# Keeping the scan state in PSUM: a Mamba-2 style block beside a top-2 mixture of experts

## The chip, the cores and the metric

The kernel runs on all 8 cores of one Trainium2 chip. Each core computes one of the 8 batch rows (2048 tokens of 1024 features) with its own copy of the weights, and no core waits for another. The time is that of the slowest core, in microseconds of device time. Engines are called TensorE (PE), VectorE (DVE), ScalarE (ACT), GpSimd (POOL) and SyncE (SP, which here only issues DMAs).

## The reference, cut to what matters

```python
xn = layernorm(x)
# selective scan, 32 heads of 64, state of 128 per head element
z, xBC, dt = split(xn @ in_proj_w)
xBC = silu(causal_conv4(xBC) + conv_b)
x_part, B, C = split(xBC)
dt = softplus(dt + dt_bias)
for t in range(L):                                   # lax.scan
    state = state * exp(A * dt[t]) + (x[t] * dt[t]) outer B[t]
    y[t]  = state . C[t]
y = y + x_part * D
g = y * silu(z)
g = g * rsqrt(mean(g ** 2) + eps) * norm_w
attn = g @ out_proj_w
# experts: top 2 of 8 by gate, softmax of the two logits
ffn = sum_e w[e] * (xn @ expert_w[e].T)
out = x + attn + ffn
```

## The kernel before

The kernel has three stages. In the first (to about 330 us) the normed tokens are transposed, and the projections, the convolution and the routing are computed; `x`, gated as SiLU of `z` and the tokens go out to DRAM (`sxd`, `szd`, `xnd`). In the second, 39 slots of 128 gathered tokens go through one expert each: TensorE transposes a slot (L1014), ScalarE copies it out (L1276), 16 matmuls of 128x512 follow (L1034), VectorE scales the result with the routing weight (`slot_out`, L1578) and SP stores it to `ysd`. These results alternate between the two halves of the PSUM tensor `PA`.

The third stage, the scan, is what the change rewrites. The 2048 tokens are 16 chunks of 128. For each chunk c:

- `x_transpose` (L1005) turns the chunk's x, loaded back as `XF`, into `PT`, and ScalarE copies it to `SX` (`sx_out`, L1287). VectorE makes `DTX` = x times dt (`decay_x`, L1589) and `XD` = x times D (`skip_x`, L1596).
- `p_half` adds the chunk's contribution to the old state in PSUM: an identity matmul puts the bf16 state `S` into `PA` (L1074), a second one adds B times `DTX` (L1079). VectorE multiplies by the chunk's decay and writes the next bf16 `S` (`state_new`, L1603). All this is done in two halves of 1024 columns, both through the left half of `PA`.
- `y_half` makes the chunk's rows in the right half of `PA`: C times old state (L1098) plus the chunk's own part `GT` times `DTX` (L1104). ScalarE copies a half to `YB` (`y_out`, L1306), VectorE decays it (`decay_y`, L1611), adds `XD` (L1618) and multiplies with silu(z) into `GG` (`gating`, L1624).
- ScalarE squares and sums `GG` (`square`, L1318); GpSimd makes the RMS factor from it (L797, L800). TensorE transposes `GG` (`y_transpose`, L1116), ScalarE copies it to `GTT` (`yt_out`, L1313), and 32 matmuls make the output projection in `PZ` (`out_proj`, L1138).
- VectorE adds `PZ` times the RMS factor to the input tokens `XC` (`residual`, L1632), then the experts' sum `U` (`expert_sum`, L1641), and SP stores it. `U` is made by two indirect DMAs of GpSimd's queue: `fetch_first` (L778) gathers each token's first expert row from `ysd`, `add_second` (L786) adds the second. Both need the last slot to have been stored.

The order is written out by hand for each engine, and each engine runs its list in order, stopping at every semaphore wait. `PT` is used as two half-buffers in turn (a `Ring`), and each new use waits for the copy-out of the one before the last. Before, the ring covers the stages up to the slots; in the scan `PT` has two fixed halves. The loops of the scan are skewed: while TensorE makes chunk c's state and rows, it makes the projection of chunk c-1, and VectorE adds the residual of chunk c-2.

## Time and profile before

| | us |
|---|---|
| median of 3 runs | 651.37 (648.86 to 755.98) |
| the profiled execution | 649.3 |
| its span on the slowest core (core 2) | 647.6 |
| spans of the 8 cores | 639.6 to 647.6 |
| PE busy | 605.2 (93%) |
| DVE busy | 428.7 (66%) |
| ACT busy | 356.6 (55%) |
| POOL busy | 171.7 (27%) |

The span runs from the first to the last instruction of a core; what lies around it is 1.7 us. One of the three runs (755.98) stands far from the other two. The busy shares are means over the three stages, so they say little about one of them: the last stage, from about 445 us on, has to be read by itself, from the rows of its timeline. In a timeline row the first number is the start, the second the time from the first start to the last end of the merged instructions; a matmul row's end contains the way through the array, so the distance between the starts of two rows is what TensorE needs.

### The profile page before, as it was taken

How to read it: one execution, taken by the hardware profiler on the slowest of the kernel's cores; microseconds unless marked ns; L12 is line 12 of the kernel's file. 1: busy time of each engine (PE TensorE's matmuls, PEld its weight loads, DVE VectorE, ACT ScalarE, POOL GpSimd, SP SyncE). 2: the span in 40 equal slices, each digit the busy share in tenths (PEclk: the TensorE clock that was granted, in tenths of full speed). 3: DMA queues.
4: the chain of work that ended last, by engine and by line, in shares of the span. 5: the costliest groups of instructions: out<-in, count | busy, mean ns of one | idle time of the engine just before them, and what ended most of it. 6: DMA issues, size and time to landing. Idle time of an engine off the chain costs nothing.

```text
span 647.6 us, 12052 instructions; the slowest of 8 cores (639.6 to 647.6 us)
## 1 busy us (share of the span) xinstructions
PE 605.2 (93%) x3679; PEld 312.2 (48%) x3742; DVE 428.7 (66%) x468; ACT 356.6 (55%) x442; POOL 171.7 (27%) x263
## 2 busy tenths in 40 slices
PE   1799999789899999989999999997899999999997
PEld 1764444334354444445555555553455555555543
DVE  3692777667999976723333333337689899888884
ACT  3465666729666676744555333323566666666652
POOL 4376222202212032112222222211532232232230
PEclk9999999979999999999999999999899999999999
DMA  8979999999999769848888463484977678586453
GB/s 194 298 233 191 166 215 201 210 193 204 200 184 199 169 113 197 214 144 255 266 260 266 149 188 118 125 169 141 278 225 215 188 226 253 167 245 195 136 164 108
DMA packets 70077, 127.28 MB, mean 197 GB/s; under 512 B 6976, under 2 KB 29760, under 8 KB 70016
## 3 DMA queue, kind: packets, MB, share of 16 engines
q0 software_dynamic: 21584, 46.49, 41.7%
q1 hardware_dynamic: 48432, 80.00, 37.3%
q8 instruction: 35, 0.57, 0.3%
q14 instruction: 26, 0.21, 0.1%
HBM read 112.66 MB, written 39.58 MB: 235 GB/s over the span
## 4 chain that ended last, share of the span: by engine, by line
PE 74%; DMA 9%; issue 5%; DVE 4%; ACT 4%; POOL 2%; DVEq 1%; SPq 0%; ACTq 0%; POOLq 0%
PE PA L1034 21%; PE PZ L1138 17%; PE PA L845 11%; PE PZ L868 8%; DMA szd<-ZST 7%; PE PT L1014 3%; DMA WZ<-wz 2%; DVE ACC L1355 2%; PE PT L1005 2%; PE PA L1104 2%; PE PA L1098 2%; PE PT L1116 2%; PE PA L1079 2%; PE PA L1074 2%; PE PZ L879 1%
## 5 line engine op out<-in xcount | busy, mean ns | idle before, releaser
L1355 DVE SCALAR_TENSOR_TENSOR ACC<-XB,CF,ACC 128x1024 f32<-128x1024 bf16 x108 | 138.1, 1284 | 49.1 <-ACT ACC L1193 42.9
L1034 PE MATMUL PA<-WE,XTT 128*128 x605 | 138.1, 379 | 1.4 <-issue 0.5
L845 PE MATMUL PA<-XN,WT 128*128 128x512 bf16 x562 | 130.6, 383 | 1.7 <-ACT ACC L1193 1.0
L1578 DVE TENSOR_SCALAR YST<-PA,WSL 128x1024 bf16<-128x1024 f32 x39 | 50.1, 1284 | 111.3 <-PE PA L1034 107.0
L868 PE MATMUL PZ<-WZ,XN 128*128 128x512 bf16 x474 | 112.9, 382 | 10.0 <-ACT ZST L1214 9.6
L1138 PE MATMUL PZ<-WOUT,GTT 128*128 128x512 bf16 x496 | 114.8, 380 | 2.0 <-ACT GTT L1313 1.1
L1034 PEld LDWEIGHTS PA<-WE,XTT 128*128 128x128 bf16 x624 | 59.6, 98 | 65.0 <-issue 0.5
L845 PEld LDWEIGHTS PA<-XN,WT 128*128 128x128 bf16 x576 | 56.8, 99 | 70.2 <-issue 5.3
L1276 ACT COPY XTT<-PT 128x1024 bf16<-128x1024 bf16 x39 | 39.4, 1011 | 90.3 <-PE PT L1014 90.3
L1138 PEld LDWEIGHTS PZ<-WOUT,GTT 128*128 128x128 bf16 x512 | 49.6, 98 | 59.1 <-issue 2.7
L868 PEld LDWEIGHTS PZ<-WZ,XN 128*128 128x128 bf16 x480 | 45.8, 98 | 65.0 <-issue 13.0
L698 POOL DMA_INDIRECT XST<-xnd,IDX x39 | 37.2, 955 | 123.6 <-PE PT L1014 102.8
L1306 ACT CAST YB<-PA 128x1024 bf16<-128x1024 f32 x32 | 32.4, 1011 | 46.1 <-PE PA L1104 46.1
L668 POOL DMA_DIRECT2D WE<-we x64 | 34.2, 540 | 82.6 <-PE PA L845 58.9
L1203 ACT ACTIVATE SXF<-ACC 128x1024 bf16<-128x1024 f32 x32 | 33.9, 1060 | 21.5 <-DVE ACC L1355 21.4
L1214 ACT ACTIVATE ZST<-PZ 128x512 bf16<-128x512 f32 x54 | 31.4, 593 | 25.1 <-DMA szd<-ZST 14.6
L1287 ACT COPY SX<-PT 128x1024 bf16<-128x1024 bf16 x32 | 31.0, 1016 | 25.6 <-PE PT L1005 23.2
L1603 DVE TENSOR_TENSOR S<-PA,WST 128x1024 bf16<-128x1024 f32 x30 | 36.7, 1223 | 12.3 <-PE PA L1079 12.3
L1193 ACT ACTIVATE ACC<-PA,CF 128x1024 f32<-128x1024 f32 x36 | 43.8, 1218 | 0.0
L1190 ACT CAST XB<-PA 128x1024 bf16<-128x1024 f32 x36 | 36.5, 1014 | 0.0
L1318 ACT ACTIVATE SQJ<-GG 128x2048 bf16<-128x2048 bf16 x16 | 30.7, 1921 | 6.9 <-DVE GG L1624 6.9
L1313 ACT COPY GTT<-PT 128x1024 bf16<-128x1024 bf16 x32 | 32.5, 1018 | 1.2 <-PE PT L1116 1.2
(156 smaller groups left out, 662.0 us busy)
## 6 DMA issues: line engine op xcount, KB each, us to landing
WE<-we POOLq DMA_DIRECT2D x64, 256.0 KB
ysd<-YST SPq DMA_DIRECT2D x39, 256.0 KB
XR<-x SPq DMA_DIRECT2D x16, 512.0 KB, 22.6
sxd<-SXF SPq DMA_DIRECT2D x32, 256.0 KB, 8.7
WOS<-wo SPq DMA_DIRECT2D x16, 512.0 KB
XF<-sxd SPq DMA_DIRECT2D x32, 256.0 KB
SZ<-szd SPq DMA_DIRECT2D x16, 512.0 KB, 7.1
XC<-x SPq DMA_DIRECT2D x16, 512.0 KB, 4.8
```

Source lines behind the costliest of these rows:

```text
L668: e.dma_start(out=WE[k][:, i * D:(i + 1) * D], in_=d["we"][i][:, k * D:(k + 1) * D]).then_inc(we_ld, 16)
L698: e.indirect_dma_start(out=XST[s % 3][:], out_offset=None, in_=xnd, in_offset=bass.IndirectOffsetOnAxis(ap=IDX[:, s:s + 1], axis=0)).then_ ...
L845: li = e.matmul(PA[:, (n % 2) * 1024 + j * 512: (n % 2) * 1024 + (j + 1) * 512], WT[b][:, k * 128:(k + 1) * 128], XN[:, k * L + half * D + ...
L868: li = e.matmul(z_bank(u), XN[:, k * L + c * 128:k * L + (c + 1) * 128], rhs, start=(k == 0), stop=(k == NK - 1))
L1034: li = e.matmul(PA[:, (s % 2) * 1024 + j * 512: (s % 2) * 1024 + (j + 1) * 512], XTT[s % 2][:, k * 128:(k + 1) * 128], WE[k][:, bass.ds(fi ...
L1138: li = e.matmul(PZ[:, j * 512:(j + 1) * 512], GTT[c % 2][:, k * 128:(k + 1) * 128], WOUT[:, k * D + j * 512: k * D + (j + 1) * 512], start ...
L1190: e.copy(XB[b][:, 4:1028], ps).then_inc(xb_ev, 1)
L1193: e.activation(ACC[b][:], ps, AF.Identity, scale=CF[:, C_CW + ft * 4:C_CW + ft * 4 + 1], bias=CF[:, C_CB + ft:C_CB + ft + 1]).then_inc(acc ...
L1276: e.copy(XTT[s % 2][:], tpb(("slot", s), True)).then_inc(st_ev, 1)
L1355: li = e.scalar_tensor_tensor(ACC[b][:], XB[b][:, 4 - t:1028 - t], CF[:, C_CW + ft * 4 + t:C_CW + ft * 4 + t + 1], ACC[b][:], ALU.mult, AL ...
L1578: e.tensor_scalar(YST[s % 2][:], PA[:, (s % 2) * 1024:(s % 2 + 1) * 1024], WSL[:, s:s + 1], None, ALU.mult).then_inc(e_ev, 1)
L1603: e.tensor_tensor(v3(S[(c + 1) % 2][:, sl], 32), v3(PA[:, 0:1024], 32), mid(WST[:, c * NH:(c + 1) * NH], 32, NH), ALU.mult).then_inc(s_new, 1)
```

## The change

The state is no longer rebuilt each chunk. It stays in `PA`, all 2048 columns of f32. `state_half(c, h)` adds B times `DTX` onto it (no identity matmul), VectorE multiplies it by the decay in place (`state_decay`, PSUM to PSUM), and ScalarE copies it to the bf16 `S` (`state_out`). Chunk 0 takes the halves in the order 1, 0.

The rows move out of `PA`: `y_quarter` makes them 512 columns at a time in the ring of `PT`, ScalarE copies the quarters into `YG`, and the decay, the skip and the gating work in place there. `XD` has one buffer. The transposes of x and of the gated rows also go through the ring.

`PZ`'s two halves are projected one after the other (`out_proj(c, j, k0, k1)`), in pieces between the other work, and `residual` has two halves. VectorE adds the experts' sum first and the residual second; GpSimd's gathers are issued one chunk further ahead. VectorE waits for `add_second(c-1)` in iteration c, where it waited in iteration c+1.

Chunk 0 is moved into the slots: its rows are made after the transposes of slots 33 to 36, its decay, skip and gating on VectorE after slots 34 to 36, its transpose before the last slot's matmuls. The loads that it needs (`SZ`, then `XC`) go out on SP among the last slots. The buffers are placed in the rooms of experts that are no longer needed.

```diff
+Y_AFTER = [33, 34, 35, 36]
...
+    r.add(("yt", 0))
+    r.add(("yt", 1))
+    r.add(("xt", 4))
+    r.add(("xt", 5))
+    for c in range(1, NCH):
+        for q in range(4):
+            r.add(("y", 4 * c + q))
+        if c + 2 < NCH:
+            r.add(("xt", 2 * (c + 2)))
+            r.add(("xt", 2 * (c + 2) + 1))
+        r.add(("yt", 2 * c))
+        r.add(("yt", 2 * c + 1))
...
+def state_at(c, h):
+
+    return 2 * c + halves(c).index(h) + 1
...
+            def state_half(c, h):
+
+                e.wait_ge(dtx, c + 1)
+                if c == 0:
+                    if h == 1:
+                        e.wait_ge(bt_ev, 2)
+                    e.wait_ge(e_ev, NSLOT - h)
+                else:
+                    e.wait_ge(s_ev, state_at(c - 1, h))
+                for j in range(2):
+                    o_ = h * 1024 + j * 512
+                    li = e.matmul(PA[:, o_:o_ + 512],
+                                  BTM[:, c * 128:(c + 1) * 128],
+                                  DTX[c % 2][:, o_:o_ + 512],
+                                  start=(c == 0), stop=True,
+                                  skip_group_check=True)
+                li.then_inc(p_mm, 1)
+
+            def y_quarter(c, q):
+                e.wait_ge(dtx, c + 1)
+                if c == 0:
+                    e.wait_ge(g_ev, 4)
+                else:
+                    e.wait_ge(s_ev, state_at(c - 1, q // 2))
+                tp_wait(e, ("y", 4 * c + q))
+                dst = tpb(("y", 4 * c + q))
+                sl = slice(q * 512, (q + 1) * 512)
+                if c > 0:
+                    e.matmul(dst, CFM[:, c * 128:(c + 1) * 128],
+                             S[c % 2][:, sl], start=True, stop=False)
+                e.matmul(dst, GT[:, c * 128:(c + 1) * 128],
+                         DTX[c % 2][:, sl], start=(c == 0), stop=True
+                         ).then_inc(y_mm, 1)
...
+            def out_proj(c, j, k0, k1):
+
+                if c == 0 and j == 0 and k0 == 0:
+                    e.wait_ge(z_ev, NZU)
+                    e.wait_ge(wo_cast, 16)
+                if c >= 1 and k0 == 0:
+                    e.wait_ge(o_ev, 2 * c - 1 + j)
...
+            state_half(0, 1)
+            out_proj(0, 0, 0, 8)
+            state_half(0, 0)
+            out_proj(0, 0, 8, 16)
+            x_transpose(2, 0)
+            x_transpose(2, 1)
+            for c in range(1, NCH):
+                if c < NCH - 1:
+                    state_half(c, 0)
+                    state_half(c, 1)
+                y_quarter(c, 0)
+                y_quarter(c, 1)
+                if c == 1:
+                    out_proj(0, 1, 0, 4)
                 else:
...
+                    out_proj(c - 1, 0, 0, 8)
+                y_quarter(c, 2)
+                y_quarter(c, 3)
...
+                    out_proj(c - 1, 0, 8, 16)
+                if c + 2 < NCH:
+                    x_transpose(c + 2, 0)
+                    x_transpose(c + 2, 1)
+                if c > 1:
+                    out_proj(c - 1, 1, 0, 12)
+                y_transpose(c)
+                out_proj(c - 1, 1, 12, 16)
...
+            for c in range(1, NCH):
+                y_out(c, 0)
+                y_out(c, 1)
+                if c < NCH - 1:
+                    state_out(c, 0)
+                y_out(c, 2)
+                y_out(c, 3)
+                if c < NCH - 1:
+                    state_out(c, 1)
                 if c + 2 < NCH:
                     sx_out(c + 2, 0)
                     sx_out(c + 2, 1)
...
+                square(c)
+                yt_out(c, 0)
+                yt_out(c, 1)
...
+            def state_decay(c, h):
+                e.wait_ge(p_mm, state_at(c, h))
+                sl = v3(PA[:, h * 1024:(h + 1) * 1024], 32)
+                e.tensor_tensor(sl, sl,
                                 mid(WST[:, c * NH:(c + 1) * NH], 32, NH),
-                                ALU.mult).then_inc(s_new, 1)
+                                ALU.mult).then_inc(s_dec, 1)
...
+            for c in range(1, NCH):
+                if c >= 2:
+                    residual(c - 2, 1)
                 if c < NCH - 1:
...
+                    state_decay(c, 0)
+                    state_decay(c, 1)
+                decay_y(c, 0)
+                decay_y(c, 1)
+                add_skip(c)
+                gating(c)
+                if c + 1 < NCH:
+                    decay_x(c + 1)
                     skip_x(c + 1)
...
+                expert_sum(c - 1)
+                residual(c - 1, 0)
```

One period of the scan on TensorE (chunk 2's), before: `CB` is the identity, `BTM` is B, `CFM` is C, `S_...` the bf16 state.

```order
L1074 MATMUL PA<-S_202,CB 128x512 x2
L1079 MATMUL PA<-DTX_186,BTM 128x512 x2
L1098 MATMUL PA<-S_202,CFM 128x512 x2
L1104 MATMUL PA<-DTX_186,GT 128x512 x2
L1116 MATMUL PT<-CB,GG_209 128x128 x16
L1074 MATMUL PA<-S_202,CB 128x512 x2
```

And now the whole period:

```order
L1092 MATMUL PA<-DTX_186,BTM 128x512 x4
L1109 MATMUL PT<-S_201,CFM 128x512
L1111 MATMUL PT<-DTX_186,GT 128x512
...
L1137 MATMUL PZ<-WOUT,GTT_207 128x512 x8
...
L1137 MATMUL PZ<-WOUT,GTT_207 128x512 x8
L1038 MATMUL PT<-CB,XF_179 128x128 x16
L1137 MATMUL PZ<-WOUT,GTT_207 128x512 x12
L1122 MATMUL PT<-CB,YG_203 128x128 x16
L1137 MATMUL PZ<-WOUT,GTT_207 128x512 x4
```

The four identity matmuls of a period are gone; the transposes of the gated rows come late, with only four matmuls of the projection behind them.

On VectorE, one period (chunk 2's), before:

```order
L1603 TENSOR_TENSOR S_203<-PA,WST 128x1024 [waits p_mm]
L1632 SCALAR_TENSOR_TENSOR XC_190<-PZ,RMS,XC_190 128x1024 [waits rms,xc_ld0,o_mm]
L1611 TENSOR_TENSOR T_205<-YB_204,EC 128x1024 [waits yb_ev]
L1603 TENSOR_TENSOR S_203<-PA,WST 128x1024 [waits p_mm]
L1611 TENSOR_TENSOR T_205<-YB_204,EC 128x1024 [waits yb_ev]
L1618 TENSOR_TENSOR T_206<-T_205,XD_188 128x2048
L1624 TENSOR_TENSOR GG_208<-T_206,SZ_185 128x2048 [waits sz_ld2,ssq,yt_tr]
```

And now, with the end of chunk 1's iteration ahead of it (the wait for the gathers of chunk 0, `y2_add0`, stands there):

```order
L1672 TENSOR_TENSOR XC_189<-U_195,XC_189 128x1024 [waits xc_ld0,y2_add0]
L1682 SCALAR_TENSOR_TENSOR XC_189<-PZ,RMS,XC_189 128x512 [waits rms,o_mm]
L1682 SCALAR_TENSOR_TENSOR XC_189<-PZ,RMS,XC_189 128x512 [waits o_mm]
L1645 TENSOR_TENSOR PA<-PA,WST 128x1024 [waits p_mm] x2
L1652 TENSOR_TENSOR YG_203<-YG_203,EC 128x1024 [waits yb_ev] x2
L1659 TENSOR_TENSOR YG_203<-YG_203,XD_188 128x2048
L1666 TENSOR_TENSOR YG_203<-YG_203,SZ_185 128x2048 [waits sz_ld2]
```

The state's decay is in place in `PA`, and the experts' sum stands ahead of the two halves of the residual.

SP's queue among the last slots, now (before, `SZ` and `XC` came only after the last `ysd`):

```order
L607 DMA XF_178<-sxd 128x4x256 [waits x_tr]
L621 DMA SZ_183<-szd 128x2048 [waits e_mm]
L591 DMA ysd<-YST_172 128x1024 [waits e_ev]
L607 DMA XF_178<-sxd 128x4x256
L591 DMA ysd<-YST_173 128x1024 [waits e_ev]
L607 DMA XF_178<-sxd 128x4x256
L621 DMA SZ_184<-szd 128x2048
...
L627 DMA XC_189<-x 128x1024
L591 DMA ysd<-YST_172 128x1024 [waits e_ev]
L627 DMA XC_190<-x 128x1024
```

Four loads of 512 KB now stand ahead of stores of the slots' results.

## Rows read from the trace of the kernel before

**Rows 1.** Spans and granted clock of the cores: the slowest.

```profile
core 2: 647.6 us, clock 0.992
```

**Rows 2.** Windows, one period: length, busy PE, PEld, DVE, ACT, POOL, clock, DMA share, GB/s.

```profile
520.75:532.90 12.15, 12.05 (x80) 6.49 (x80) 10.87 (x10) 7.68 (x8) 3.52 (x5) 1.00 0.72 198
```

**Rows 3.** Timeline, TensorE, one period of the scan: start, length, instruction, [idle before].

```profile
528.62 0.59 PE L1074 MATMUL PA<-S,CB 128*128 128x512 bf16 x2
...
536.42 1.06 PE L1005 MATMUL PT<-CB,XF 128*128 128x128 bf16 x16
537.31 3.62 PE L1138 MATMUL PZ<-WOUT,GTT 128*128 128x512 bf16 x15
...
540.77 0.59 PE L1074 MATMUL PA<-S,CB 128*128 128x512 bf16 x2
```

**Rows 4.** Timeline, VectorE, the same period.

```profile
529.75 1.22 DVE L1603 TENSOR_TENSOR S<-PA,WST 128x1024 bf16<-128x1024 f32 x1 [0.61 <-PE PA L1079]
...
534.39 0.69 DVE L1611 TENSOR_TENSOR T<-YB,EC 128x1024 bf16<-128x1024 bf16 x1
535.17 1.22 DVE L1618 TENSOR_TENSOR T<-T,XD 128x2048 bf16<-128x2048 bf16 x1
536.47 1.23 DVE L1624 TENSOR_TENSOR GG<-T,SZ 128x2048 bf16<-128x2048 bf16 x1
537.61 1.22 DVE L1589 TENSOR_TENSOR DTX<-SX,DTER 128x2048 bf16<-128x2048 bf16 x1
538.75 1.22 DVE L1596 TENSOR_TENSOR XD<-SX,DVB 128x2048 bf16<-128x2048 bf16 x1
```

**Rows 5.** Timeline, ScalarE, the same period.

```profile
533.28 1.01 ACT L1306 CAST YB<-PA 128x1024 bf16<-128x1024 f32 x1 [0.69 <-PE PA L1104]
534.18 1.02 ACT L1313 COPY GTT<-PT 128x1024 bf16<-128x1024 bf16 x1
537.18 1.93 ACT L1287 COPY SX<-PT 128x1024 bf16<-128x1024 bf16 x2 [1.97 <-PE PT L1005]
```

**Rows 6.** Costliest groups: shapes, count | busy us, mean ns of one | idle before.

```profile
L1214 ACT ACTIVATE ZST<-PZ 128x512 bf16<-128x512 f32 x54 | 31.4, 593 | 25.1 <-DMA szd<-ZST 14.6
...
L1318 ACT ACTIVATE SQJ<-GG 128x2048 bf16<-128x2048 bf16 x16 | 30.7, 1921 | 6.9 <-DVE GG L1624 6.9
...
L1652 DVE SCALAR_TENSOR_TENSOR XC<-PZ,RMS,XC 128x512 f32<-128x512 f32 x2 | 1.5, 751 | 4.4 <-PE PZ L1138 4.4
```

**Rows 7.** Timeline from the last slots into the scan.

```profile
435.46 1.28 DVE L1578 TENSOR_SCALAR YST<-PA,WSL 128x1024 bf16<-128x1024 f32 x1 [4.30 <-DMA ysd<-YST]
...
437.78 7.07 PE L1034 MATMUL PA<-WE,XTT 128*128 x32
...
445.03 1.28 DVE L1578 TENSOR_SCALAR YST<-PA,WSL 128x1024 bf16<-128x1024 f32 x1 [1.04 <-PE PA L1034]
...
454.51 1.05 PE L1116 MATMUL PT<-CB,GG 128*128 128x128 bf16 x16 [1.83 <-DVE GG L1624]
```

**Rows 8.** Timeline, GpSimd: the first gather from `ysd` and the first adding one.

```profile
449.31 0.94 POOL L778 DMA_INDIRECT U<-ysd,PU  x1 [21.37 <-DMA ysd<-YST]
...
460.20 1.63 POOL L786 DMA_INDIRECT U<-ysd,PU  x1 [8.71 <-DMA U<-ysd,PU]
```

**Rows 9.** The tile `U`, DMAs issued in 445:460 and 460:461, to landing.

```profile
DMA to landing us min/median/max: 10.1/10.9/11.6
...
DMA to landing us min/median/max: 7.8/7.8/7.8
```

**Rows 10.** Windows at the start of the scan, columns as in rows 2.

```profile
456.00:460.00 4.00, 3.10 (x8) 1.29 (x10) 2.45 (x3) 2.17 (x4) 0.00 (x0) 0.63 1.02 284
460.00:464.00 4.00, 4.00 (x25) 1.98 (x24) 2.68 (x3) 1.93 (x2) 3.38 (x4) 0.94 1.00 314
```

**Rows 11.** Timeline, the end.

```profile
637.25 7.07 PE L1138 MATMUL PZ<-WOUT,GTT 128*128 128x512 bf16 x31 [1.15 <-ACT GTT L1313]
...
644.43 0.75 DVE L1652 SCALAR_TENSOR_TENSOR XC<-PZ,RMS,XC 128x512 f32<-128x512 f32 x1 [2.70 <-PE PZ L1138]
```

More of the change, by code:

```diff
@@ L375, in build_nc @@
         SXO = [WZO + 8192, WZO + 12288]
-        w = WEO
+        early = [room(k, 0) for k in range(NK)]
+        free = [[room(k, 2), room(k, 0) + 16384] for k in range(NK)]
         def rooms(name, n, cols, dt, first=()):
-            nonlocal w
             size = cols * (4 if dt == F32 else 2)
@@ L384, in rooms @@
                 if i < len(first):
-                    made.append(at("%s%d" % (name, i), cols, dt, first[i]))
+                    off = first[i]
                 else:
-                    made.append(at("%s%d" % (name, i), cols, dt, w))
-                    w += size
+                    stretch = next(f for f in free if f[0] + size <= f[1])
+                    off = stretch[0]
+                    stretch[0] += size
+                made.append(at("%s%d" % (name, i), cols, dt, off))
             return made
@@ new lines, in y_transpose @@
+            def y_transpose(c):
+                e.wait_ge(gate, c + 1)
+                for h in range(2):
+                    tp_wait(e, ("yt", 2 * c + h))
+                    dst = tpb(("yt", 2 * c + h), True)
+                    for j in range(8):
+                        k = h * 8 + j
+                        li = e.transpose(dst[:, j * 128:(j + 1) * 128],
+                                         YG[c % 2][:, k * 128:(k + 1) * 128],
+                                         ident)
+                    li.then_inc(yt_tr, 1)
@@ new lines, in out_proj @@
+            def out_proj(c, j, k0, k1):
[4 more added lines that the diff above has]
+                    e.wait_ge(o_ev, 2 * c - 1 + j)
+                for k in range(k0, k1):
+                    if k % 8 == 0 and j == 0:
+                        e.wait_ge(yt_ev, 2 * c + k // 8 + 1)
+                    li = e.matmul(PZ[:, j * 512:(j + 1) * 512],
+                                  GTT[c % 2][:, k * 128:(k + 1) * 128],
+                                  WOUT[:, k * D + j * 512:
+                                       k * D + (j + 1) * 512],
+                                  start=(k == 0), stop=(k == 15))
+                if k1 == 16:
+                    li.then_inc(o_mm, 1)
@@ L1061, in prog_tensor @@
                         x_transpose(i // 2, i % 2)
+                    if s + 1 in Y_AFTER:
+                        y_quarter(0, Y_AFTER.index(s + 1))
+                else:
+                    y_transpose(0)
                 slot_expert(s)
[L1064 to L1083 removed]
@@ L1612, in decay_y, with add_skip @@
+                e.tensor_tensor(sl, sl,
                                 mid(EC[:, c * NH:(c + 1) * NH], 32, NH),
-                                ALU.mult).then_inc(t1, 1)
+                                ALU.mult)
+            def add_skip(c):
+                g = YG[c % 2][:]
+                e.drain()
+                e.tensor_tensor(g, g, XD[:], ALU.add)
             def gating(c):
                 b = c % 3
+                g = YG[c % 2][:]
+                e.wait_ge(sz_ld[b], 16 * (c // 3 + 1))
@@ L1662, in prog_vector @@
                 slot_out(s)
+                if s == 30:
+                    decay_x(0)
+                if s == 33:
+                    skip_x(0)
+                if s == 34:
+                    decay_y(0, 0)
                 if s == 35:
-                    decay_x(0)
+                    decay_y(0, 1)
+                    add_skip(0)
+                if s == 36:
+                    gating(0)
                 if s == 37:
                     decay_x(1)
-            skip_x(0)
-            for c in range(NCH + 2):
-                if c < NCH - 1:
-                    state_new(c, 0)
-                if 2 <= c <= NCH:
-                    residual(c - 2)
-                if c < NCH:
-                    decay_y(c, 0)
-                if c < NCH - 1:
-                    state_new(c, 1)
-                if c < NCH:
-                    decay_y(c, 1)
-                    gating(c)
-                if 2 <= c + 1 < NCH:
+                    skip_x(1)
+            state_decay(0, 1)
+            state_decay(0, 0)
+            for c in range(1, NCH):
+                if c >= 2:
+                    residual(c - 2, 1)
+                if c < NCH - 1:
+                    state_decay(c, 0)
[5 more added lines that the diff above has]
+                if c + 1 < NCH:
                     decay_x(c + 1)
-                if c + 1 < NCH:
                     skip_x(c + 1)
-                if 2 <= c <= NCH:
-                    expert_sum(c - 2)
-                if c == NCH:
-                    expert_sum(NCH - 1)
-                if c == NCH + 1:
-                    last_residual()
+                expert_sum(c - 1)
+                residual(c - 1, 0)
+            expert_sum(NCH - 1)
+            residual(NCH - 2, 1)
+            residual(NCH - 1, 0)
+            residual(NCH - 1, 1)
         with nc.Block() as blk:
```

305 lines of the change are left out of this document (99 added, 206 removed).

## The prediction, made before the changed kernel ran

> **What bounds the kernel now.** First the spans of the cores: the slowest needs 647.6 us at a clock of 0.992 [rows 1], so the clock takes little from it. Then the windows of the scan. In a period of 12.15 us TensorE is busy for 12.05, VectorE for 10.87, ScalarE for 7.68, and DMA has room [rows 2]. The timeline says what that busy TensorE does: from one identity matmul to the next chunk's are 12.15 us, 16 matmuls of 128x512 need 3.46 (0.216 each), 16 transposes 0.89 [rows 3]. 48 matmuls and 32 transposes are 12.15: no hole is left. VectorE waits 0.61 us for TensorE in it [rows 4]. So the scan is bound by TensorE, with VectorE close behind. Only its start and end have holes: the last expert matmul has left TensorE at 437.78 + 32 x 0.216 = 444.7 and the first transposes of gated rows wait for VectorE until 454.5 [rows 7]; from 456 to 460 the granted clock is 0.63, between its two levels of 1.2 and 2.4 GHz, then 0.94 for 4 us [rows 10], a loss of 1.5 + 0.2 = 1.7 us; at the end 1.15 us go by until `GTT` is there [rows 11].
>
> I count from t = 0 at 444.7. The last matmul has left at about 644.2, 0.3 ahead of the residual that waits for it [rows 11]: t = 199.5. What follows it (residual half, store) stays.
>
> **What the engines must do in a new period.** TensorE loses 4 of 48 matmuls: 12.15 - 4 x 0.216 = 11.29 us.
>
> VectorE, from start to start [rows 4]: 1.14 us for 1024 columns f32 or 2048 bf16, 1.30 where a drain stands behind it, 0.78 for `decay_y` with a drain. Without one its 0.69 becomes 0.60, and a residual half of 0.75 [rows 6] becomes 0.68. A period now has two decays of the state (2.28), two of rows (1.38), the skip (1.30), gating (1.14), `decay_x` and a drain (1.30), `skip_x` (1.14), the experts' sum and a drain (1.30), two residual halves (1.36): 11.20.
>
> The decay from PSUM to PSUM is nowhere in this trace. Below it is bounded by the one that reads PSUM and writes SBUF, 1.22 us [rows 4]; nothing in the rows is quicker for 1024 f32 columns, so I exclude a gain. Above by reading and writing one after the other, 2.45. I take 1.22: the scaling of a slot, another form out of PSUM, needs 1.28 [rows 7], so the form moves this little.
>
> ScalarE: 1024 columns every 0.90 [rows 5]. A quarter of 512 is bounded by the SiLU's 0.59 us [rows 6], from start to start 0.48, and by a whole copy's 0.90; I take 0.59, the same size out of PSUM. Four quarters 1.92, two state copies 1.80 (new), four other copies 3.64, the square 1.92 [rows 6]: 9.3 us.
>
> **The new loop.** The three lists are tied. In iteration c the second quarter-pair of ScalarE stands behind `state_out(c,0)`, that waits for VectorE's `state_decay(c,0)`, and VectorE's `decay_y(c,1)` waits for the fourth quarter. From decay to decay: 1.22, hand-over 0.1, state copy 0.90, quarters 0.48 + 0.59, hand-over 0.1, `decay_y` 0.78, skip 1.30, gating 1.14, `decay_x` 1.30, `skip_x` 1.14, experts' sum 1.30, residual halves 1.36. Sum 11.7 us. Meanwhile VectorE has only the other decay and 0.60 to do and is idle for 0.5. TensorE's 11.29 fits in. Another ring: the x transposes, two `SX` copies, the square and two `GTT` copies on ScalarE, then quarter 1 of the next chunk (the PSUM ring waits for the second `GTT` copy), eight matmuls, two quarters, eight matmuls, transposes: about 11.4. So I expect 11.7 per chunk against 12.15, VectorE the bound. From chunk 2 to 15 that is 13 x 11.7 = 152.1.
>
> **The start.** Chunk 0's rows and transposes go into the slots: 4 x 0.216 + 0.89 = 1.75 us more of TensorE there. `SZ` goes out ahead of stores that VectorE already waits for (4.30 us until 435.46 [rows 7]); TensorE was then a slot ahead and did not stop. I put 0.3 on it (0 to 3).
>
> Behind the last slot: eight matmuls, `state_half(0,0)` left by 2.6, decay by 4.1, state copy 5.1, two `SX` copies 6.9, the square 8.8, chunk 1's four quarters with a state copy between 11.7, then VectorE's `decay_y`, skip, gating, `decay_x`, `skip_x`: it comes to the experts' sum of chunk 0 at 17.5. TensorE stands for some 4 us before `y_transpose(1)`, since only four matmuls of chunk 0's projection are left behind it.
>
> Now the moved sum must wait for the gathers. The last slot is scaled from 445.03 to 446.3 [rows 7]; the first gather is issued at 449.31, when it is stored, that is t = 4.6, and nothing in the change makes that earlier; the adding one is issued 10.9 later [rows 8] and lands after 7.8 [rows 9]: t = 23.3. Before, VectorE asked for it much later. So VectorE waits 5.8 us, with the residual that frees `PZ` behind it, and TensorE's projection of chunk 1 behind that. The second residual half then starts at 23.3 + 1.30 + 0.68 = 25.3, and TensorE has had two holes: I put the same 1.7 us of low clock on it as before [rows 10] (0 to 3.4).
>
> **The end.** From that point of chunk 15, at 25.3 + 152.1 = 177.4: TensorE starts 0.2 later, the quarters are ready 2.8, copied 3.7, gated 7.1; the square and the first copy add 3.0 with hand-overs, 32 matmuls 6.9: 17.2 us, t = 194.6.
>
> **Sum.** 194.6 + 1.75 + 0.3 + 1.7 = 198.4 against 199.5: 1.1 us less. From the profiled 649.3: **648 us**. The median of the three runs, 651.37, lies 2 above it, within the spread of the two that agree (648.9 and 651.4). What 13 x 0.45 us and the shorter start give, the gathers, the slots and the clock take back.
>
> **Rivals.**
>
> *A, the gathers come in time.* `XF`, `SZ` and `XC` loads were in flight at the first gather; now `SZ` and `XC` of two chunks have been loaded, but `XF` goes out 2 us earlier. With the gathers before 17.5, no 5.8 and no second hole: 648.2 - 5.8 - 1.7 = 641. For it: later gathers land in 7.8 [rows 9]. Against it: the first took 10.9 with the same two megabytes of `XF` beside it. The Trainium skill, DMA: Bandwidth & Descriptors, section SWDGE vs HWDGE vs iDMA, says that a DMA engine takes its queues in turn, software-made and hardware-made descriptors coming through different ones. By that rule the gathers get half of the 284 GB/s [rows 10], an estimate of 3.7 us for two of 256 KB, and A holds; the trace, with 10.9 us, does not agree.
>
> *B, TensorE stays the bound.* The loop has slack that I don't see (shorter drains, quicker quarters), the period is 11.29, and A holds too: 13 x 0.41 = 5.3 less, 635. For it: VectorE's own sum is below 11.29. Against it: the chain through ScalarE.
>
> *C, the quarters don't come cheap.* A 512-column copy costs 0.9 like a whole one: both it and the one behind it are in the loop, +0.8, or the ring of `PT`, now shared by four kinds of tile, stops TensorE. Period 12.1 to 12.5: 654 to 658. The change then doesn't do what it says, shorten the period.
>
> *D, slower: the decay in place.* If PSUM to PSUM takes 2.45 us, VectorE's sum is 11.20 + 2 x 1.23 = 13.7 and the period with it: 13 x 2.0 = 26 more, 674. It makes the kernel over 2% slower from a period of 12.8, which is decays of 1.95 us each. Nothing but the missing row speaks for it.
>
> **Numbers.** Forecast 0.48 (own range 643 to 654, by the bounds of gathers, clock and slots), A 0.22, B 0.13, C 0.10, D 0.07. Faster by over 2% (below 636.3, about what a measurement of this kernel can tell from no change) is B and a little of A: 0.15. Slower (above 662.3) is D: 0.07. Within: 0.78. The range 636 to 658 leaves out D and most of B.
>
> **What would show it.** Period in the timeline: 11.7, with VectorE idle some 0.5 before `decay_y` and released by ScalarE; 11.29 without holes on TensorE is B. `state_decay` of 1.22. Quarter copies of 0.59. At chunk 0's experts' sum a VectorE wait of about 6 us released by a DMA; in A none. A hole of 4 us ahead of TensorE's `y_transpose(1)`. No growth of slots 33 to 38 beyond 2 us. It is wrong if the gathers land elsewhere than t = 23, or if an instruction that I price by its neighbour is off by 0.1 or more, since the loop takes it 13 times.

## The result, and the profile after

| us | before | changed |
|---|---|---|
| median | 650.12 (4 runs) | 657.15 (4 runs, 653.54 to 658.46) |
| ratio to before, 95% interval | | 1.0101 [1.006, 1.0142] |
| profiled execution | 649.3 | 657.7 |
| its span on the slowest core | 647.6 (core 2) | 656.1 (core 6) |
| spans of the 8 cores | 639.6 to 647.6 | 636.9 to 656.1 |

The changed kernel is 1% slower, where 0.2% less was forecast. In some executions of these kernels the cores of one die show a far lower granted clock and the time is longer (755.98 us in the kernel before): the ratios leave these out, the medians do not, and e9_rms below, with two such executions of four, is given as the mean of the other two (640.31 and 641.96) without a ratio. The cores of one execution now lie 19 us apart:

```profile
core 3: 636.9 us, clock 0.997
...
core 6: 656.1 us, clock 0.986
```

Two cuts of the trace make this readable. One is the **slots' part**, from the start of the first expert matmul to the start of the last; the other is the **scan's part**, from there to the end. Means over the cores, with their range, here and below from the one profiled execution of each kernel:

| us | slots' part | scan's part | one period |
|---|---|---|---|
| before | 155.1 (154.7 to 156.3) | 202.4 (201.5 to 203.2) | 12.15 |
| changed | 161.2 (157.1 to 165.2) | 199.8 (195.2 to 203.1) | 11.77 |

Thirteen periods give back 4.9 us. The slots take 6.1 us more, and on the slowest cores the scan's part is no shorter than it was. The profiled execution of the kernel before was a quick one: the mean of its eight spans is 642.6 us, where the 72 executions that the experiments' ratios use have 643.0 to 648.0, in the mean 645.5. The changed kernel has 648.1 in the profiled execution and 648.1 to 648.4 in all four. So part of what these tables show as lost can lie between two executions and not between the two kernels.

**One period** of the changed kernel, first the window (columns as in [rows 2]), then VectorE's timeline:

```profile
553.59:565.36 11.77, 11.60 (x78) 5.96 (x76) 10.91 (x12) 9.82 (x13) 4.26 (x5) 1.00 0.80 226
```

```profile
553.59 2.35 DVE L1645 TENSOR_TENSOR PA<-PA,WST 128x1024 f32<-128x1024 f32 x2
555.85 0.68 DVE L1652 TENSOR_TENSOR YG<-YG,EC 128x1024 bf16<-128x1024 bf16 x1
556.99 0.69 DVE L1652 TENSOR_TENSOR YG<-YG,EC 128x1024 bf16<-128x1024 bf16 x1 [0.46 <-ACT YG L1320]
```

VectorE has one wait in it, 0.46 us, for ScalarE's fourth quarter. This is the loop that was forecast at 11.7. The groups of the page price its two unknown instructions (shapes, count | busy, mean ns | idle before):

```profile
L1320 ACT CAST YG<-PT 128x512 bf16<-128x512 f32 x64 | 36.1, 593 | 7.3 <-PE PT L1111 6.6
L1645 DVE TENSOR_TENSOR PA<-PA,WST 128x1024 f32<-128x1024 f32 x30 | 35.4, 1224 | 2.0 <-PE PA L1092 1.9
```

**The last slots** of core 6 are where the time went. VectorE, then TensorE, in the timeline:

```profile
436.71 1.28 DVE L1619 TENSOR_SCALAR YST<-PA,WSL 128x1024 bf16<-128x1024 f32 x1 [6.86 <-DMA ysd<-YST]
...
443.11 1.28 DVE L1619 TENSOR_SCALAR YST<-PA,WSL 128x1024 bf16<-128x1024 f32 x1 [4.52 <-DMA ysd<-YST]
```

```profile
436.47 0.61 PE L1047 MATMUL PT<-CB,XST 128*128 128x128 bf16 x8 [1.18 <-DMA XST<-xnd,IDX]
...
438.96 5.39 PE L1067 MATMUL PA<-WE,XTT 128*128 x16 [1.88 <-ACT XTT L1306]
```

Before, VectorE had one such wait here, of 4.30 us on core 2, and TensorE was far enough ahead not to notice [rows 7]. Now there are two, TensorE runs out of work, its gathered slot rows (`XST`) are late as well, and the 16 matmuls that come next take 5.39 us in place of 3.62, since the granted clock has fallen (window columns as in [rows 2]):

```profile
436.00:440.00 4.00, 1.65 (x13) 1.03 (x14) 1.88 (x2) 1.01 (x1) 0.00 (x0) 1.00 1.07 133
440.00:444.00 4.00, 4.00 (x13) 1.45 (x12) 0.89 (x1) 0.00 (x0) 0.00 (x0) 0.57 0.80 251
```

**The start of the scan** on core 6, VectorE, TensorE and GpSimd:

```profile
478.60 1.23 DVE L1672 TENSOR_TENSOR XC<-U,XC 128x1024 f32<-128x1024 bf16 x1 [7.45 <-DMA U<-ysd,PU]
```

```profile
480.99 3.57 PE L1137 MATMUL PZ<-WOUT,GTT 128*128 128x512 bf16 x8 [7.65 <-DVE XC L1682]
```

```profile
458.44 0.94 POOL L817 DMA_INDIRECT U<-ysd,PU  x1 [29.23 <-DMA ysd<-YST]
...
469.84 1.63 POOL L825 DMA_INDIRECT U<-ysd,PU  x1 [9.21 <-DMA U<-ysd,PU]
471.77 1.00 POOL L817 DMA_INDIRECT U<-ysd,PU  x1 [0.30 <-issue]
473.08 1.55 POOL L825 DMA_INDIRECT U<-ysd,PU  x1 [0.30 <-issue]
474.70 0.24 POOL L838 TENSOR_SCALAR RMS<-SS 128x1 f32<-128x1 f32 x1
```

The experts' sum of chunk 0 waits 7.45 us for the adding gather. TensorE stands for 7.65 us and then does 8 matmuls in 3.57 us at half clock. Over the cores that wait is 1.2 to 7.5 us, and the scan's part goes with it: 195.2 us on core 3 (1.2), 202.8 on core 6. The last row matters later: the RMS factor of chunk 0 stands behind five gathers in GpSimd's queue, the four shown and one at 459.7 that the list leaves out.

### The profile page after: what moved, and what is told of

It reads as the page before. It is cut to its first block, busy times and chain, and to the rows that moved or that the text cites. A ratio compares the mean times of both kernels' runs of the same rounds, so it can differ in the third digit from the quotient of the medians.

```text
span 656.1 us, 12353 instructions; the slowest of 8 cores (636.9 to 656.1 us)
## 1 busy us (share of the span) xinstructions
PE 604.3 (92%) x3686; PEld 304.8 (46%) x3686; DVE 430.2 (66%) x483; ACT 388.9 (59%) x504; POOL 179.8 (27%) x263
## 4 chain that ended last, share of the span: by engine, by line
PE 75%; DMA 13%; issue 4%; DVE 2%; POOL 2%; ACT 2%; SPq 1%; DVEq 1%; ACTq 0%; POOLq 0%
PE PA L1067 18%; PE PZ L1137 16%; PE PA L886 15%; PE PZ L909 11%; DMA szd<-ZST 4%; DMA U<-ysd,PU 3%; PE PT L1047 2%; DMA WZ<-wz 2%; PE PT L1122 2%; PE PT L1109 2%; PE PT L1038 2%; DMA XST<-xnd,IDX 2%; PE PT L1111 2%; PE PA L1092 2%; DVE ACC L1396 1%
## 5 line engine op out<-in xcount | busy, mean ns | idle before, releaser
L1067 PE MATMUL PA<-WE,XTT 128*128 x624 | 143.1, 382 | 2.7 <-ACT XTT L1306 1.9
L1137 PE MATMUL PZ<-WOUT,GTT 128*128 128x512 bf16 x512 | 121.9, 383 | 10.0 <-DVE XC L1682 7.6
L1137 PEld LDWEIGHTS PZ<-WOUT,GTT 128*128 128x128 bf16 x512 | 48.2, 98 | 68.5 <-issue 18.6
L1334 ACT CAST S<-PA 128x1024 bf16<-128x1024 f32 x30 | 30.9, 1029 | 25.9 <-DVE PA L1645 25.9
L1320 ACT CAST YG<-PT 128x512 bf16<-128x512 f32 x64 | 36.1, 593 | 7.3 <-PE PT L1111 6.6
L1645 DVE TENSOR_TENSOR PA<-PA,WST 128x1024 f32<-128x1024 f32 x30 | 35.4, 1224 | 2.0 <-PE PA L1092 1.9
L1338 ACT ACTIVATE SQJ<-YG 128x2048 bf16<-128x2048 bf16 x16 | 30.6, 1912 | 7.8 <-DVE YG L1666 6.5
```

The source lines that it names most:

```text
L1067: li = e.matmul(PA[:, (s % 2) * 1024 + j * 512: (s % 2) * 1024 + (j + 1) * 512], XTT[s % 2][:, k * 128:(k + 1) * 128], WE[k][:, bass.ds(fi ...
L1137: li = e.matmul(PZ[:, j * 512:(j + 1) * 512], GTT[c % 2][:, k * 128:(k + 1) * 128], WOUT[:, k * D + j * 512: k * D + (j + 1) * 512], start ...
L1320: e.copy(YG[c % 2][:, q * 512:(q + 1) * 512], tpb(("y", 4 * c + q))).then_inc(yb_ev, 1)
L1645: e.tensor_tensor(sl, sl, mid(WST[:, c * NH:(c + 1) * NH], 32, NH), ALU.mult).then_inc(s_dec, 1)
```

## The experiments

The theory: the scan's gain is real; it is lost again in chunk 0's sum, which waits for its rows, and in the slots, because loads for the scan stand ahead of the slots' stores in SP's queue. The rivals: the wait at the start only changes its place when it is taken away; the work added to the slots is itself too much for an engine. The expectations name theories by letters, each stated where it comes up. Each ratio is to the kernel before, run beside it on the same chip.

| run | median us | ratio [95% interval] | slots' part | scan's part | period |
|---|---|---|---|---|---|
| e1_xf_early | 655.66 | 1.0089 [1.0056, 1.0122] | 159.3 | 201.0 | 11.77 |
| e2_loads_late | 654.00 | 1.0055 [1.0028, 1.0082] | 158.3 | 201.7 | 11.77 |
| e3_sum_late | 654.59 | 1.0060 [1.0037, 1.0082] | 160.6 | 197.9 | 11.95 |
| e4_copy_last | 655.39 | 1.0070 [1.0047, 1.0093] | 160.8 | 200.6 | 11.68 |
| e5_sum0_late | 654.30 | 1.0038 [1.0011, 1.0065] | 161.2 | 198.2 | 11.77 |
| e6_order | 653.82 | 1.0032 [1.0007, 1.0057] | 161.0 | 198.3 | 11.49 |
| e7_light | 655.73 | 1.0045 [1.0015, 1.0074] | 160.0 | 202.0 | 11.77 |
| e8_all | 648.66 | 0.9971 [0.9945, 0.9996] | 158.1 | 195.4 | 11.49 |
| e11_sum0_rms | 648.87 | 0.9980 [0.9960, 1.0000] | 160.9 | 194.9 | 11.77 |
| e9_rms | (641.1) | none | 159.0 | 190.9 | 11.49 |
| e10_defer | 642.29 | 0.9882 [0.9842, 0.9923] | 158.9 | 190.9 | 11.49 |
| e12_three | 642.36 | 0.9865 [0.9837, 0.9893] | 159.0 | 191.0 | 11.49 |

### e1_xf_early: the second pair of x, four slots earlier

```diff
-XT_AFTER = [25, 27, 29, 31]
+XT_AFTER = [25, 26, 27, 28]
...
-                if 32 <= s < 36:
-                    pair_x(1, s - 32)
+                if 28 <= s < 32:
+                    pair_x(1, s - 28)
```

> The changed kernel, but the second pair of x chunks is transposed and loaded four slots earlier (its four loads beside slots 28 to 31, not 32 to 35), so that the small-packet loads no longer stand among the SZ and XC loads. Theory L (the loads among the last slots hold up the stores of slot results, VectorE waits for a store, TensorE stops): on the slowest cores the slot stage, from the first to the last expert matmul, is 165 us now and goes to about 157 to 160; the time falls from 657 to about 650 to 653. Rival W (the work of chunk 0 itself, put into the slots, costs the 8 us): the slot stage stays at about 165 and the time at 657.

Slots 159.3 in place of 161.2, and 161.2 on the slowest core in place of 165.2: some 2 us of the slots' loss, near what the theory asked. But the scan's part is 1.2 longer, with the same loads beside the gathers as before this edit, and the time shows no net gain that the intervals tell.

### e2_loads_late: SZ and XC behind the last store

```diff
-                if s == 34:
-                    chunk_z(1)
-                if s == 36:
-                    chunk_res(0)
-                if s == 37:
-                    chunk_res(1)
```

(issued behind the last slot's store instead)

> The changed kernel, but only the first SZ load stays among the slots; the second SZ and both XC loads are issued behind the last store. Theory L: three of the four extra loads are gone from there, of which the one ahead of slot 34's store is on the way of the first long wait; slot stage about 158 to 160 on the slowest cores, against 165, and the time about 651 to 653. Rival W: slot stage 165, time 657. Theory G (the moved experts' sum waits for the gathers) adds: more loads now stand beside the first gathers, so they land no earlier than 23 to 26 us behind the last expert matmul, and VectorE's wait there stays 5 to 8 us.

The slots fall by 2.9 us on the mean, to 158.3, so the loads are a part of the slots' loss. The same loads then run beside the gathers and the scan's part grows by 1.9. How much of that is their doing is less clear: chunk 0's sum starts 24.0 us behind the last expert matmul on the mean, 22.4 in the changed kernel, but 23.4 in e1_xf_early and 23.5 in e4_copy_last, which leave the loads beside the gathers as they were. That the loads' cost moves from the slots to the gathers fits these numbers and is not shown by them.

### e3_sum_late: every experts' sum one chunk later

```diff
-                expert_sum(c - 1)
+                if c >= 2:
+                    expert_sum(c - 2)
                 residual(c - 1, 0)
```

> The changed kernel, but VectorE adds the experts' sum one chunk later, behind the residual, as before the change; the wait for the gathers of chunk 0 moves from iteration 1 to iteration 2. Theory G: the VectorE wait of 7.4 us for a DMA at chunk 0's sum and TensorE's hole of 7.6 us behind it go, and with them most of the stretch at low clock; time from 657 to about 649 to 651. Rival H (the scan's start is slow for other reasons, the chain of square, copies and gating, and the wait only lies over it): the hole only gets shorter by 2 us or less, time 655 or more. The slot stage stays at 165 on the slowest cores in either.

The wait for the rows is gone and the scan's part is 1.9 shorter, although the drain that the sum now needs is paid in each period: 11.95 in place of 11.77, some 2.3 us over 13. The time, 654.59, lies between G's 649 to 651 and H's 655. That the gain is not larger points to something else that holds the start.

### e4_copy_last: quarters ahead of the state copies on ScalarE

```diff
                 y_out(c, 0)
                 y_out(c, 1)
-                if c < NCH - 1:
-                    state_out(c, 0)
                 y_out(c, 2)
                 y_out(c, 3)
                 if c < NCH - 1:
+                    state_out(c, 0)
                     state_out(c, 1)
```

> The changed kernel, but ScalarE copies all four quarters of a chunk's rows before the two state copies. Theory P (the period of 11.77 us is the ring VectorE decay, ScalarE state copy, third and fourth quarter, VectorE decay of rows; VectorE itself needs 11.2 to 11.3): the wait of 0.46 us before the second decay of rows shrinks or goes and the period is 11.3 to 11.5; 13 periods give 3.5 to 6 us, time about 652 to 653. Rival V (VectorE's own work is the bound and the wait is only slack before something else): period 11.7 or more, time 657.

The period falls by only 0.09, to V's "11.7 or more" within 0.02, though for another reason than V's. A second ring stands right behind the first; VectorE still waits for a quarter:

```profile
563.49 0.69 DVE L1651 TENSOR_TENSOR YG<-YG,EC 128x1024 bf16<-128x1024 bf16 x1 [0.37 <-ACT YG L1320]
```

Read backwards on TensorE's list: quarters 2 and 3 stand behind eight matmuls of the projection, and these wait for the first residual half, which VectorE does last in the iteration.

### e6_order: both rings opened

e4_copy_last, and on VectorE:

```diff
                     decay_x(c + 1)
-                    skip_x(c + 1)
                 expert_sum(c - 1)
                 residual(c - 1, 0)
+                if c + 1 < NCH:
+                    skip_x(c + 1)
```

> Two orders inside a period are changed, no work is: ScalarE copies the four quarters of rows before the two copies of the state, and VectorE does the next chunk's skip product behind the first residual half in place of ahead of it, so that the rows' PSUM half comes free sooner. Theory R (the period of 11.77 us is set by rings of hand-overs, through the state copies and through the residual half that frees the PSUM tile of the quarters, not by the busy time of one engine): the period falls to 11.3 to 11.45, and with 13 periods the time by about 4.5 us, to 651 to 653. Rival V (VectorE's own work with its hand-overs fills the period): it stays at 11.69 to 11.77 and the time at 655 to 657. Slots and the first sum's wait stay as in the changed kernel.

```profile
560.00:571.49 11.49, 11.45 (x80) 6.03 (x77) 10.92 (x12) 9.62 (x13) 4.39 (x4) 1.00 0.79 228
```

The period is 11.49, 0.28 less from two orders and no work removed, just above the range given; so is the time, 653.82. TensorE is now busy in 11.45 of it, and VectorE's wait for the fourth quarter has shrunk from 0.46 us to 0.17. Theory R holds: orders, not busy time, set the 11.77. What the second order gives without the first was not run.

### e5_sum0_late: chunk 0's sum alone, one iteration later

```diff
-                expert_sum(c - 1)
+                if c == 2:
+                    expert_sum(0)
+                if c >= 2:
+                    expert_sum(c - 1)
```

> Only chunk 0's experts' sum moves on VectorE: from iteration 1 of the scan to iteration 2, behind chunk 0's first residual half, with one drain; loads, slots and period stay. Theory G (the start of the scan is lost to the sum's wait for its gathered rows): that wait of 1.2 to 7.5 us and TensorE's hole of 7.6 us ahead of chunk 1's projection go, the time from the last expert matmul to the end falls from 199.8 us (mean over the cores of the changed kernel) to about 195, the whole to 651 to 653 us. Rival H (the gathers or ScalarE stop something else a few us later, so the wait only changes its place): that stretch stays at 199 or more and the time at 655 to 658. The period is 11.77 us in both, and the slots' part of the loss (about 4 us above what their extra matmuls need) is left.

Scan's part 198.2: neither 195 nor 199. VectorE no longer waits for rows, yet the residual that comes next waits on every core, 1.1 to 4.05 us, for the RMS factor, which GpSimd computes behind its gathers:

```profile
464.81 1.63 POOL L827 DMA_INDIRECT U<-ysd,PU  x1 [8.18 <-DMA U<-ysd,PU]
466.74 1.52 POOL L819 DMA_INDIRECT U<-ysd,PU  x1 [0.30 <-issue]
468.57 1.55 POOL L827 DMA_INDIRECT U<-ysd,PU  x1 [0.30 <-issue]
470.19 0.24 POOL L840 TENSOR_SCALAR RMS<-SS 128x1 f32<-128x1 f32 x1
```

So H is right in its form (the wait changes its place), with a cause that can be taken away. This became theory Q.

### e11_sum0_rms: the RMS factor ahead of the adding gathers

e5_sum0_late, and on GpSimd:

```diff
             fetch_first(0)
             fetch_first(1)
-            add_second(0)
-            fetch_first(2)
-            add_second(1)
             for c in range(NCH):
                 ...
+                if c == 0:
+                    add_second(0)
+                if c + 2 < NCH:
+                    fetch_first(c + 2)
+                if c + 1 < NCH:
+                    add_second(c + 1)
```

> As e5_sum0_late, and on GpSimd chunk 0's RMS factor (two small operations) is computed ahead of the adding gather of chunk 0 in place of behind three more gathers; every gather of later chunks moves one place back. Theory Q (in e5_sum0_late VectorE's wait for the rows went, but the first residual half then waited for the RMS factor, which stands behind the same gathers in GpSimd's queue, so that only a part came back): VectorE's wait ahead of the first residual half falls from 4 to 8 us to under 1, and the time from the last expert matmul to the end falls to 192 to 194 us on all cores, from 195.0 to 200.1 in e5_sum0_late; the time is 649 to 651. Rival S (what the gathers delay there is the loop's start, whatever waits for them, or a later chunk's sum waits in its place): the stretch stays at 195 to 200 and the time at 653 to 655. Slots and period as in the changed kernel (11.77 us).

```profile
467.72 1.41 DVE L1687 SCALAR_TENSOR_TENSOR XC<-PZ,RMS,XC 128x512 f32<-128x512 f32 x2 [0.16 <-issue]
```

The wait is gone on every core, and with it the spread: 194.5 to 195.6 where the changed kernel had 195.2 to 203.1. That is above the 192 to 194 expected: the second period, in which two sums and a drain now stand, takes 13.9 to 14.8 us. The time is 648.87, 8 us under the changed kernel's median, by two edits that touch only the order of the first chunk's work. Q is shown, S refuted.

### e7_light: e1_xf_early and e2_loads_late together

> Among the last slots only chunk 0's loads are left: SZ and XC of chunk 1, and XC of chunk 0, go out behind the last slot's store, and the second pair of XF loads four slots earlier; work and order of the engines stay. Theory L (the slots are 161.2 us in place of 155.1 because loads of the scan stand ahead of the slots' stores in the queue): the time from the first to the last expert matmul falls to about 157 on all cores, which is 155.1 plus the 1.75 of the added matmuls and transposes, and the whole to 652 to 654 us. Rival W (it is the added work itself, on ScalarE, TensorE or VectorE, that delays the slots): it stays at 159 to 161 and the time at 654 to 657.

The mean is 160.0, the worst core 166.4, and VectorE waits longer than ever for a store there, with one `SZ` load and the megabyte of `XF` left among the last slots:

```profile
440.86 1.28 DVE L1616 TENSOR_SCALAR YST<-PA,WSL 128x1024 bf16<-128x1024 f32 x1 [11.47 <-DMA ysd<-YST]
```

L as stated (157 on all cores) falls, and slots and time lie in the ranges that W gave; what speaks against W's cause is in the table of idle times below. What can be said of the loads comes from all kernels together. The six with the slots of the changed kernel (it, e3, e4, e5, e6, e11) have 160.6 to 161.2, mean 161.0; the six that keep one of the four loads (e2, e7, e8, e9, e10, e12) 158.1 to 160.0, mean 158.9. That is 2.1 us less. But all of these except e2 also have `XF` four slots earlier, and e1_xf_early, with that alone and all four loads, is at 159.3. Taking three loads out gives 2.9 us, moving `XF` 1.9, and both together 2.0 on the mean of five kernels.

### e8_all, e9_rms, e10_defer: the parts together

e8_all is e7_light, e5_sum0_late and e6_order in one:

> All of it together: the lighter loads among the slots, chunk 0's sum one iteration later, quarters ahead of the state copies, skip product behind the residual half. If the three theories hold and add, the slots need 157 to 158 us, the stretch from the last expert matmul to the end 190 to 192, and the time is 640 to 645 us, faster than before the change by 1 to 1.5%. If only the period's part holds: 651. If the parts stand in each other's way (the sum's wait returns because the later loads delay the gathers): 646 to 650.

Faster than before by 0.3%, and 4 to 9 us behind the 640 to 645 of parts that add. It is in the range given for parts that stand in each other's way, but not by the wait named there. VectorE's timeline showed why, and was the reason for e11_sum0_rms and the two that follow:

```profile
472.74 0.75 DVE L1684 SCALAR_TENSOR_TENSOR XC<-PZ,RMS,XC 128x512 f32<-128x512 f32 x1 [8.06 <-POOL RMS L840]
```

e9_rms adds the GpSimd edit above:

> e8_all with the RMS factor of chunk 0 ahead of the adding gathers on GpSimd. Theory Q: VectorE's wait of 4.0 to 8.1 us ahead of chunk 0's first residual half goes, the time from the last expert matmul to the end is 189 to 190 us on every core, in place of 192.9 to 197.9, and TensorE is not left idle there for 5.5 us; with slots of 158 the time is 641 to 645. Rival S: the stretch stays at 193 to 198 and the time at 647 to 649.

190.7 to 191.8 on the eight cores, where e8_all had 192.9 to 197.9. Q holds here as well.

e10_defer adds one line on SP, ahead of the third pair of x:

```diff
             chunk_z(2)
+            e.wait_ge(y1_ld[0], 16)
             for j in range(4):
                 pair_x(2, j)
```

> e9_rms, and SyncE holds the second megabyte and more of loads back (XF of the third pair and all behind it) until chunk 0's first gather has landed. If gathers and these loads get in each other's way, the first gathers land in 5 to 8 us in place of 10 to 12, and where e9_rms still waits for a sum's rows or for the RMS factor that wait goes: up to 2 us less than e9_rms. If e9_rms has no such wait left, the two are the same within 0.3%. If the loads held back are then late for chunk 2 or chunk 4 (XC, XF), the second or third period grows and it is 1 to 4 us slower than e9_rms.

The first two gathers on core 3, issue to landing, in e9_rms and then in e10_defer:

```profile
DMA to landing us min/median/max: 9.8/9.9/10.0
```

```profile
DMA to landing us min/median/max: 6.0/6.1/6.1
```

Holding the loads back makes the gathers 3.9 us quicker on this core and 2.9 us on the mean (the first one 6.1 in place of 9.0 over the eight cores), and it buys nothing: the wait was already covered, and the scan's part is 190.9 in both. The time, 642.29, is 1.2% below the kernel before.

### e12_three: a third buffer for the slots' results

```diff
-                if s >= 2:
-                    e.wait_ge(ys_st[s % 2], 16 * (s // 2))
-                e.tensor_scalar(YST[s % 2][:],
+                if s >= 3:
+                    e.wait_ge(ys_st[s % 3], 16 * (s // 3))
+                e.tensor_scalar(YST[s % 3][:],
```

> e10_defer with a third buffer for the scaled rows of the expert slots (YST), so that VectorE may run a slot further ahead of the stores. Theory M (what the slots still need beyond the 1.75 us of added matmuls and transposes, 158.9 us on the mean in place of 156.9, is VectorE waiting 3 to 6 us for a store that is late near the 425th to 437th us, which passes to TensorE because there are two buffers only): VectorE's waits for stores shrink to under 2 us, the slots need 156.5 to 157.5 us on every core, and the time is 638 to 641 us. Rival N (the late stores are one sign of a DMA stretch in which the slots' row gathers are late as well, and TensorE waits for those): VectorE's waits go, TensorE's waits for XST stay or grow, the slots stay at 158 to 160 and the time at 641 to 643.

N holds. VectorE's waits for stores are gone on seven cores (2.28 us on the eighth); the slots' part stays at 159.0. It and e10_defer are the same within their intervals, and both beat the kernel before and the changed one.

**What the slots lost** is read by adding up TensorE's idle times between the first and the last expert matmul:

| kernel, core | slots' part | idle in all | released by |
|---|---|---|---|
| changed, 3 | 157.1 | 0.24 | VectorE's gating 0.24 |
| changed, 0 | 162.1 | 3.52 | VectorE's gating 2.88 (behind a scaling that had stood for 4.46), `XF` 0.46 |
| changed, 6 | 165.0 | 5.63 | `XTT` 1.88 (behind a late `XST`), `XF` 1.58, `XST` 1.18, nothing shown 0.99 |
| e7_light, 3 | 166.4 | 7.44 | VectorE's scaling 4.57, `XST` 2.39 |
| e12_three, 3 | 157.1 | 0.29 | nothing shown 0.29 |
| e12_three, 6 | 161.9 | 3.07 | `XF` 1.80, nothing shown 0.76, `XST` 0.51 |

Without idle time the slots need some 156.9, the 155.1 of before and the added 1.75 of TensorE; the least of any core is 156.3. So W is wrong: the added work costs what it was priced at. What is above it in the changed kernel is, on the mean over the cores, 3.1 us of idle time and 1.1 us of half clock behind the longer holes. The 24.5 us that TensorE is idle on the eight cores together go by what released it: 6.2 us VectorE's scaling and gating, which stand behind late stores; 8.4 us gathered slot rows (`XST`, and `XTT` behind it); 5.2 us `XF`; 4.8 us nothing that the profile shows. So the stores, the path of the prediction, are a quarter of it. `XF` has its own place, ahead of everything that the change puts on SP; core 6 of the changed kernel:

```profile
385.45 0.61 PE L1038 MATMUL PT<-CB,XF 128*128 128x128 bf16 x8 [1.58 <-DMA XF<-sxd]
```

Four of eight cores of the changed kernel wait for it there and none of the kernel before, with the same issues at the same times. The loads have no margin in either: on the cores that do not wait TensorE comes to the last of them some 6.2 us after its issue, and where the traces have its landing it took 5.8 to 7.2 us before and 5.6 to 7.6 in the changed kernel. Whether the four waits come from the change or from the execution is open; so is why `XST` and stores stay late in the light kernels, 2.0 us on the mean above 156.9.

## Why the prediction was wrong

**What bounds the kernel, the new loop: right.** The period was forecast at 11.7 by the ring through `state_out` and is 11.77, with VectorE idle for 0.46 us (0.5 said) before `decay_y`, released by ScalarE. The decay in place takes 1.22 us as taken, so D is out; a quarter 0.593 as taken, so C is out; the period is not 11.29, so B is out. The ring was not alone: in e4_copy_last, with it opened, the period stays at some 11.7. By TensorE's list what holds it there is a ring that I did not list, through the first residual half and eight matmuls; e6_order, which opens both, bears that out.

**The start: the mechanism right, its size right on the mean and under on the slowest cores.** The sum waits for the gathers, 7.45 us on core 6 in place of 5.8, but 1.2 on core 3. On core 6 the adding gather is issued 11.4 us after the first (10.9 said), and the first goes out 5.1 us after the last expert matmul starts (4.6 said, from its end, 0.2 later). Core 6's scan part is 202.8; the forecast's sum comes to 199.9 (its 194.6 for the last matmul, 3.6 that follow it in the kernel before, 203.1 - 199.5, and 1.7 of clock). The mean over the cores is 199.8. On core 6 the low clock cost what was said, half speed for 3 us and a little after it. The hole ahead of `y_transpose(1)` is 2.18 us with 1.25 before it, 4 was said. What the step left out is that the RMS factor would wait in the same queue, which no trace of before shows since it never came last.

**Rival A** (641) did not come about: the gathers did not come in time on any core, and where nothing waits for them (e11_sum0_rms) the slots' loss still leaves the time at 649. The Trainium skill, DMA: Bandwidth & Descriptors, section SWDGE vs HWDGE vs iDMA, has the DMA engines take software-made and hardware-made queues in turn; the estimate from it was 3.7 us for two gathers. The traces do not bear that estimate out: on core 3 two gathers took 9.9 us beside loads and, with the third and fourth pair of x held back, 6.1 (e9_rms and e10_defer).

**The failed step is the term "I put 0.3 on it (0 to 3)"** for the slots: `SZ` goes out ahead of stores that VectorE already waits for. Its size in the profiled execution is 161.2 - 155.1 - 1.75 = 4.4 us on the mean and 8.1 on core 6, beyond its own upper bound. I had read from [rows 7] that TensorE "was then a slot ahead and did not stop" and took that as cover for loads of 2 MB. The cover was one slot, 3.9 us, and a wait of 4.30 had used it up.

What the runs show in its place is wider than the path I had in mind. Stores behind the loads are a quarter of TensorE's idle time in the slots; the gathered rows and `XF` are more than half, and I had put nothing on them. Taking three of the four loads away gives back 2.9 of the 4.4 (e2_loads_late), moving `XF` alone 1.9, both together 2.0; a third buffer that ends VectorE's waits for stores (e12_three) leaves the light kernel's slots where they were. The rest, 2.0 us on the mean, is open, and the quick execution of the kernel before may be part of it. From core to core the sum closes (core 6 here, core 2 in the forecast): slots +8.0 against the forecast, scan +2.9, core 6's start 1.2 earlier than core 2's in the kernel before, in all 9.7; the span is 656.1 in place of 646.5.

A second thing adds to the size. The time is that of the slowest of eight cores. Before, all eight had slots of 154.7 to 156.3, so one core stood for all; once cores are held by DMAs, they spread by 8 us and the slowest counts, not the mean. Over all the executions named above the mean of the spans rises by 2.8 us (645.5 to 648.3) and the slowest core's by 5.5 (649.5 to 655.0). So the sign does not hang on the spread, but half of the size does.

## What to carry to other kernels

When a stage already shows an engine waiting on a DMA, with another engine just not stopped by it, the slack is spent. Look then at every DMA of that stage that an engine stands close behind, here row gathers and `XF` as well as the stores, and bound the cost on the slowest core and not on one core's trace. A step that waits longer than before must be followed along every queue in which something small stands behind it; here two tiny GpSimd operations behind five gathers held TensorE, and moving them took 3.3 us out of the scan's part. Where two edits may act on the same loss (here the loads and `XF` in the slots), only the combined kernel tells what they are worth. And a baseline of one profiled execution is held against the spans of its other executions before a small difference is read from it.

## What the runs showed of the hardware

- A `tensor_tensor` of 128x1024 f32 from PSUM to the same place in PSUM takes 1224 ns, the same as PSUM to SBUF in bf16 [rows 4].
- Two gathers of 128 rows of 2 KB land 6.1 us after issue or 9.9 on core 3, by what loads are in flight beside them (e10_defer, e9_rms); over the eight cores the first takes 5.0 to 8.1 and 7.8 to 10.0.
- After TensorE has stood for 7 us its next 8 matmuls take 3.57 us in place of 1.89 (a granted clock of 0.50 from 480 to 484 us on core 6 of the changed kernel). With the holes of e11_sum0_rms, the longest 2.18 us there, five cores show 1.00 in that stretch, and three fall to 0.50 all the same: on core 0, at 0.50 from 466 to 468 us, the next 4 matmuls of the projection take 1.91 us in place of 1.02.
